# One table row per token instead of two, written in one piece; the next gather issued ahead of the scatter, six blocks ahead instead of five

## The diff under test

One row per token and both of its shares in that row. `table` shrinks from 4608 rows to 2304 (plus spare rows), in the order partition by partition, so that each partition's 18 rows lie in one run of 18,576 bytes, in the tile `xr` as in HBM. One DMA writes all of it, after the routing. The load of expert 3's weights stands behind it. A gathered row no longer tells its pair: VectorE derives `row = place >> 1` (what to gather) and a selector `choice` from the lowest bit of `place`, and per block picks the share with two small instructions (`pair`, `share_of`). The scatter's index is now `place`. So the ring buffer `xb` is free once the block is scaled; the gather waits for `y_out` of block n - 6 and stands ahead of the scatter. VectorE's `share` takes on the wait for the scatter of the block that used its `ys` buffer six blocks ago. The multiplication of `right` moves from GpSimd to VectorE, and `right` moves to another part of memory. `sums` gets the same partition order, which makes the runs of its final reads 9216 bytes long.

```diff
@@ def clear_table(sp, table, fill, filled):
-    spare = table[2 * T:2 * T + RING * P, :].rearrange("(b p) c -> p b c", p=P)
+    spare = table[T:T + RING * P // 2, :].rearrange("(b p) c -> p b c", p=P)
...
-            table_rows = table[0:2 * T, :].rearrange("(t p a) c -> p t a c", p=P, a=2)
+            table_rows = table[0:T, :].rearrange("(p t) c -> p t c", t=NT)
@@ def first_loads(sp):
             load_weights(sp, 0)
-            if not shared:
-                for a in range(2):
-                    sp.dma_start(table_rows[:, :, a, 0:D], x[:]).then_inc(table_in, 16)
             load_weights(sp, 1)
...
                 load_weights(sp, 2)
-                load_weights(sp, 3)
                 sp.wait_ge(rows_copied, 1)
                 sp.wait_ge(rows_marked, 1)
                 sp.wait_ge(routed, 1)
-                for a in range(2):
-                    sp.dma_start(table_rows[:, :, a, D:D + ROW - P], xr[:, a]).then_inc(table_in, 16)
+                sp.dma_start(table_rows, xr).then_inc(table_in, 16)
+                load_weights(sp, 3)
...
-                sp.dma_start(z[:, part], sums[0:2 * T, :].rearrange("(t p a) c -> p t a c", p=P, a=2)[:, part]).then_inc(sums_in[c], 16)
+                order = "(t p a) c -> p t a c" if shared else "(p t a) c -> p t a c"
+                sp.dma_start(z[:, part], sums[0:2 * T, :].rearrange(order, p=P, a=2)[:, part]).then_inc(sums_in[c], 16)
@@ GpSimd
-                pool.wait_ge(codes_set, 3)
-                pool.wait_ge(mask_set, 1)
-                for a in range(2):
-                    nc.gpsimd.tensor_tensor(right[:, a, :, 0, :], right[:, a, :, 0, :],
-                                            tiles[:].rearrange("p (t a) -> p t a", a=1).to_broadcast([P, NT, NB]), ALU.mult).then_inc(right_set, 1)
-                pool.wait_ge(table_in, 64)
+                pool.wait_ge(table_in, 16)
                 pool.wait_ge(placed, 1)
...
             def gather(n, u, q):
                 if q:
-                    pool.wait_ge(y_sent[u], 16 * q)
+                    pool.wait_ge(y_out, NS + n - R + 2)
                 nc.gpsimd.indirect_dma_start(out=xb[u][:], out_offset=None, in_=table,
-                                             in_offset=bass.IndirectOffsetOnAxis(ap=place[:, n:n + 1], axis=0)).then_inc(x_in[u], 16)
+                                             in_offset=bass.IndirectOffsetOnAxis(ap=row[:, n:n + 1], axis=0)).then_inc(x_in[u], 16)
+
+            def send_placed(n, u, q):
+                pool.wait_ge(y_out, NS + n + 2)
+                nc.gpsimd.indirect_dma_start(out=sums, out_offset=bass.IndirectOffsetOnAxis(ap=place[:, n:n + 1], axis=0),
+                                             in_=ys[u][:], in_offset=None).then_inc(y_sent[u], 16)
...
-                unrolled(NB, R, (0, send), (R - 1, gather))
+                unrolled(NB, R, (R, gather), (0, send_placed))
@@ ScalarE
-                nc.scalar.activation(xr[:, 0, :, 0:DB], x[:, :, P:D], ACT.Copy).then_inc(rows_copied, 1)
+                nc.scalar.activation(xr[:, :, 0:D], x[:], ACT.Copy).then_inc(rows_copied, 1)
@@ VectorE, prologue
-                for a in range(2):
-                    ins = nc.vector.tensor_scalar(right[:, a, :, 1, :], right[:, a, :, 0, :], codes[:, a:a + 1], None, ALU.mult)
-                ins.then_inc(mask_set, 1)
+                ch.link(nc.vector.tensor_scalar(held(1), held(0), codes[:, 0:1], None, ALU.mult))
+                TT(held(0), held(0), spread(tiles[:].rearrange("p a t -> p (a t)"), NB), ALU.mult).then_inc(right_set, 1)
...
-                nc.vector.tensor_copy(place[:], found[:, 0]).then_inc(placed, 1)
+                ch.link(nc.vector.tensor_copy(place[:], found[:, 0]))
+                nc.vector.tensor_scalar(row[:], place[:], 1, None, ALU.arith_shift_right).then_inc(placed, 1)
+                ch.link(nc.vector.tensor_scalar(which[:], place[:], 1, None, ALU.bitwise_and))
+                ch.link(nc.vector.tensor_copy(choice[:, :, 1], which[:]))
+                ch.link(nc.vector.tensor_scalar(choice[:, :, 0], choice[:, :, 1], -1.0, 1.0, ALU.mult, ALU.add))
@@ VectorE, rows_lo and share
+                if not shared:
+                    TT(pair[:, u, :], xb[u][:, 2 * P:], choice[:, bass.ds(n, 1), :].rearrange("p a k -> p (a k)"), ALU.mult).then_inc(paired, 1)
                 TT(xsl[:, u % 2], px[:, 0:2 * P].rearrange("p (c q) -> p c q", c=2), xsh[:, u % 2], ALU.subtract).then_inc(xl_done, 1)
+                if not shared:
+                    dve.wait_ge(paired, n + 1)
+                    TR(share_of[:, u:u + 1], pair[:, u, :], AX, ALU.add).then_inc(chosen, 1)
...
+                if not shared:
+                    dve.wait_ge(chosen, n + 1)
+                    if type(q) is not int or q > 0:
+                        dve.wait_ge(y_sent[u], 16 * q)
```

More of the change, by code:

```diff
@@ L886, in experts @@
         else:
[L887 to L893, removed]
+            N_X, N_L, N_R = NT * (ROW + DB), 2 * NT * P // 2, 2 * NT * 2 * NB
+            xr = spare[:, 0:N_X].rearrange("p (t c) -> p t c", c=ROW + DB)
+            left = spare[:, N_X:N_X + N_L].bitcast(F16).rearrange("p (a t q) -> p a t q", a=2, q=P)
+            right = w[:, 6:8].rearrange("p e c -> p (e c)")[:, 2 * COLS - N_R:].rearrange("p (a t k n) -> p a t k n", a=2, k=2, n=NB)
+            codes_i, codes = sb("codes_i", [P, 1], I32), sb("codes", [P, 1])
+            tiles_i, tiles = sb("tiles_i", [P, 2, NT], I32), sb("tiles", [P, 2, NT], F16)
             QB = -(-NB // RING)
@@ L898, in experts @@
             found, empty, place = sb("found", [P, 2, NB]), sb("empty", [P, NB]), sb("place", [P, NB], I32)
+            row, which, choice = sb("row", [P, NB], I32), sb("which", [P, NB], I32), sb("choice", [P, NB, 2])
+            pair, share_of = sb("pair", [P, R, 2]), sb("share_of", [P, R])
         xb = [sb(f"xb{u}", [P, ROW + DB]) for u in range(R)]
@@ L912, in experts @@
         h_out, h_back = sem("h_out"), sem("h_back")
-        iotas_set, codes_set, counted_set, table_in, mask_set, right_set, left_set, found_done, placed = (
-            sem(n) for n in ("iotas_set", "codes_set", "counted_set", "table_in", "mask_set", "right_set", "left_set", "found_done", "placed"))
+        iotas_set, codes_set, counted_set, table_in, right_set, left_set, found_done, placed, paired, chosen = (
+            sem(n) for n in ("iotas_set", "codes_set", "counted_set", "table_in", "right_set", "left_set", "found_done", "placed", "paired", "chosen"))
         h_done, g_done, t_done, y_done = (sem(n) for n in ("h_done", "g_done", "t_done", "y_done"))
@@ L996, in _ @@
             nc.gpsimd.memset(ones[:], 1.0)
-            last = xr.shape[3] - 1
-            for a in range(2):
-                nc.gpsimd.iota(xr[:, a, :, last:last + 1].bitcast(I32), pattern=[[2 * token[1], NT]], base=a, channel_multiplier=2 * token[0])
             if shared:
+                for a in range(2):
+                    nc.gpsimd.iota(xr[:, a, :, ROW - 1:ROW].bitcast(I32), pattern=[[2 * token[1], NT]], base=a, channel_multiplier=2 * token[0])
                 nc.gpsimd.tensor_copy(xr[:, 1, :, 0:D], x[:]).then_inc(rows_marked, 1)
@@ L1217, in _ @@
                 dve.wait_ge(counted_set, 1)
-                ch.link(TT(right[:, :, :, 0, :].rearrange("p a t n -> p (a t) n"), repeat(counted[:, 0:NB], 2 * NT), spread(pos_f[:, 0], NB), ALU.is_equal))
+                held = lambda k: right[:, :, :, k, :].rearrange("p a t n -> p (a t) n")
+                ch.link(TT(held(0), repeat(counted[:, 0:NB], 2 * NT), spread(pos_f[:, 0], NB), ALU.is_equal))
                 dve.wait_ge(codes_set, 3)
-                for a in range(2):
-                    ins = nc.vector.tensor_scalar(right[:, a, :, 1, :], right[:, a, :, 0, :], codes[:, a:a + 1], None, ALU.mult)
-                ins.then_inc(mask_set, 1)
+                ch.link(nc.vector.tensor_scalar(held(1), held(0), codes[:, 0:1], None, ALU.mult))
+                TT(held(0), held(0), spread(tiles[:].rearrange("p a t -> p (a t)"), NB), ALU.mult).then_inc(right_set, 1)
                 for a in range(2):
@@ L1268, in share @@
                 dve.wait_ge(y_done, NS + n + 1 + AHEAD)
-                nc.vector.tensor_scalar(ys[u][:], py[:, 0:D], xb[u][:, ROW + DB - 2:ROW + DB - 1], None, ALU.mult).then_inc(y_out, 1)
+                if not shared:
+                    dve.wait_ge(chosen, n + 1)
+                    if type(q) is not int or q > 0:
+                        dve.wait_ge(y_sent[u], 16 * q)
+                part = xb[u][:, ROW + DB - 2:ROW + DB - 1] if shared else share_of[:, u:u + 1]
+                nc.vector.tensor_scalar(ys[u][:], py[:, 0:D], part, None, ALU.mult).then_inc(y_out, 1)
             if shared:
@@ L1922, in build @@
         slots = nc.dram_tensor("slots", [NB * P, ROW], F32, kind="Internal").ap()
-        table = nc.dram_tensor("table", [2 * T + RING * P, ROW + DB], F32, kind="Internal").ap()
+        table = nc.dram_tensor("table", [T + RING * P // 2, ROW + DB], F32, kind="Internal").ap()
```

21 lines of the change are left out of this document (10 added, 11 removed).

## What the kernel has to compute

```python
x = _layernorm(hidden_states, ln_gamma, ln_beta)       # tokens: 2304 x 192
probs = jax.nn.softmax(tokens @ router_w, axis=-1)     # 8 experts
topw, topi = jax.lax.top_k(probs, TOP_K)               # the best 2
topw = topw / jnp.sum(topw, axis=-1, keepdims=True)
h = jax.nn.silu(jnp.einsum('td,edf->etf', tokens, w1)) # 192 -> 768
y = jnp.einsum('etf,efd->etd', h, w2)                  # 768 -> 192
out = jnp.einsum('te,etd->td', gates, y)               # gates: topw at topi, else 0
return residual + out
```

## Baseline

| | before |
|---|---|
| median of 3 runs (lowest to highest) | 1302.98 us (1301.89 to 1304.15) |
| the profiled execution: time / span | 1304.47 us / 1302.7 us |
| granted TensorE clock, mean share of full speed | 0.852 |
| PE, DVE, ACT, POOL busy (share of the span) | 913.7 (70%), 822.3 (63%), 567.1 (44%), 482.0 (37%) us |

### Its profile

The page is one execution under the profiler, slowest core; times in us unless marked ns, Lnnn a source line. Parts: engine busy times, 40 slices in busy tenths (PEclk is TensorE's granted clock), DMA queues, the critical chain, the costliest instruction groups (busy, mean ns, idle before and its releaser), DMA issues. The chain is left out here.

```text
span 1302.7 us, 25132 instructions
## 1 busy us (share of the span) xinstructions
PE 913.7 (70%) x8661; PEld 649.8 (50%) x8662; DVE 822.3 (63%) x1412; ACT 567.1 (44%) x1031; POOL 482.0 (37%) x502
## 2 busy tenths in 40 slices
PE   6878449258779999634778788878831567778870
PEld 6874235235546666422455555556730345666660
DVE  6968779767734454573398888889828553332325
ACT  2453100435523333334577777783642443333330
POOL 1133200437002222355565555565771233333331
PEclk9995659669989999965699988898965789999995
DMA  8406000226461222220000000000019531111115
GB/s 250 138 16 168 0 1 0 93 76 210 160 228 54 58 58 58 72 73 0 2 2 2 2 2 2 2 2 2 3 26 283 129 115 40 44 41 39 42 35 166
DMA packets 54844, 87.73 MB, mean 67 GB/s; under 512 B 17389, under 2 KB 45713, under 8 KB 52329
## 3 DMA queue, kind: packets, MB, share of 16 engines
q1 hardware_dynamic: 46560, 68.83, 18.3%
q0 software_dynamic: 7920, 17.72, 4.1%
q10 hardware_dynamic: 281, 0.04, 0.0%
HBM read 60.78 MB, written 25.39 MB: 66 GB/s over the span
## 5 line engine op out<-in xcount | busy, mean ns | idle before, releaser
L1032 POOL DMA_INDIRECT sums<-f_ys,f_xb x86 | 86.3, 1003 | 330.0 <-DVE f_ys L1270 330.0
L1260 DVE TENSOR_TENSOR f_gl<-f_pt,f_gh 128x512 f16<-128x512 f32 (+1 forms) x104 | 82.8, 796 | 120.4 <-ACT f_gh L1107 120.4
L1339 PE MATMUL f_py<-f_w,f_gh 128*128 (+1 forms) x1004 | 119.3, 248 | 6.5 <-DVE h L1265 4.7
L1254 DVE SCALAR_TENSOR_TENSOR f_g<-f_ph,f_act 128x512 f32<-128x512 f32 x61 | 42.1, 689 | 91.1 <-ACT f_act L1096 91.1
L1339 PEld LDWEIGHTS f_py<-f_w,f_gh 128*128 128x128 f16 x1004 | 88.9, 99 | 9.9 <-DVE f_gl L1260 4.9
L1869 POOL TENSOR_TENSOR at_qsl<-at_qs,at_qsh 128x864 f16<-128x864 f32 x32 | 58.3, 1822 | 83.0 <-ACT at_qsh L1699 65.7
L1096 ACT ACTIVATE f_act<-f_ph 128x512 f32<-128x512 f32 x61 | 36.4, 597 | 119.3 <-PE f_ph L88 119.0
L1350 PE MATMUL f_pt<-ident,f_g 128*128 128x128 f32 x502 | 74.1, 278 | 11.9 <-DVE f_gl L1260 11.9
L1088 ACT ACTIVATE f_xsh<-f_px 128x256 f16<-128x256 f32 x86 | 33.1, 384 | 107.0 <-PE f_px L1358 107.0
L1350 PEld LDWEIGHTS f_pt<-ident,f_g 128*128 128x128 f32 x502 | 62.5, 144 | 30.1 <-DVE f_g L1254 14.2
L1107 ACT ACTIVATE f_gh<-f_pt 128x512 f16<-128x512 f32 (+1 forms) x104 | 71.3, 685 | 14.2 <-PE f_pt L1350 14.2
(11 more groups left out here) (422 smaller groups left out, 2897.1 us busy)
## 6 DMA issues: line engine op xcount, KB each, us to landing
room<-in_f_w SPq DMA_DIRECT2D x9, 1408.0 KB, 7.1
pp_x<-in_x SPq DMA_DIRECT2D x18, 480.0 KB, 3.5
room<-in_f_w SPq DMA_DIRECT2D x6, 1344.0 KB, 7.3
f_xr<-sums SPq DMA_DIRECT2D x4, 1152.0 KB, 7.3
f_xb<-slots SPq DMA_DIRECT2D x43, 96.0 KB, 1.9
pp_wl<-in_tok_w SPq DMA_DIRECT2D x5, 720.0 KB, 14.6
table<-h SPq DMA_DIRECT2D x2, 1728.0 KB, 18.3
slots<-fill SPq DMA_DIRECT2D x5, 679.0 KB, 10.5
```

The lines of the kernel that those rows point to most:

```text
L1032: nc.gpsimd.indirect_dma_start(out=sums, out_offset=bass.IndirectOffsetOnAxis(ap=xb[u][:, ROW + DB - 1:ROW + DB].bitcast(I32), axis=0), in ...
L1260: TT(gl[:, u % 2], pt[:].rearrange("p (m q) -> p m q", m=nm), gh[:, u % 2], ALU.subtract).then_inc(gl_done, 1)
L1339: ins = nc.tensor.matmul(py[:, 0:D], a[:, v, k, :], w[:, e, o + k * D:o + (k + 1) * D], start=(j == 0 and k == 0), stop=(j == 2 and k == n ...
```

## Forecast, written ahead of the run

The last stage decides; its loop was bound by late gathered rows, not TensorE. Gains of 15.3 + 4.3 + 47.1 + 1.0 = 67.7 us from 1304.47 give 1236.8, less 1.5 to the median: forecast 1235 us, range 1226 to 1257.

## On the chip

Faster: a run takes 4.4% less time than it did.

| | before | changed |
|---|---|---|
| median (lowest to highest), 3 runs each | 1302.98 us (1301.89 to 1304.15) | 1244.84 us (1244.45 to 1246.95) |
| ratio, 95% interval | | 0.9558 (0.9536 to 0.958) |
| profiled span | 1302.7 us | 1242.7 us |

The range held; the forecast of 1235 was 10 us too low. First the window of the loop, from the transposes of block 8 to those of block 42, as in the earlier trace rows; then the wait of TensorE that is left in it.

The account below looks back on a forecast made before the run.

Parts of the forecast that it names:

- (a): Start of the last stage: table write in by 1002, first gather at 1002.0 plus 0.3 instead of 1017.66; minus 15.3 us.
- (b): First eight blocks, bound by VectorE: block 6 gathered earlier, `f_xsl` of block 7 at 1044.8; minus 4.3 us more.
- (c): Loop of 34 turns: rows never late, TensorE-bound turns of 4.15 us instead of 5.54; minus 47.1 us.
- (d): Tail: final reads in runs of 9216 bytes instead of 1536; minus 1.0 us.
- Rival 1: Loop: a turn keeps a longer gap, 4.76 us a turn, 1256 us; chance 0.14.
- Rival 2: Start: table write shares the way with expert 3's load and ends at 1009; 7 us later, 1242 us; chance 0.07.
- Rival 3: Loop: slower than before, gathers landing later or POOL's issues stretched; 1320 us at landings of 10.5 us; chance 0.03.
- Rival 4: Loop: rows were late for another reason, as the DMA engines' pace; only start and tail gains remain, 1287 us; chance 0.03.

Follow-up runs that it names:

- the increment: `pool.sem_inc(y_seen, 1)` put back between the scatter's wait and the scatter, on the changed kernel: 1246.92 us; with gathers of block n + 5 behind the scatter: 1295.49 us.
- five ahead: Changed kernel, but each GpSimd turn is again the scatter of block n, then the gather of block n + 5: 1278.99 us, ratio to before 0.976.

## Looking back

### Why the prediction was right in the whole, and where it missed

**(a) The start: −15.3 forecast, −14.7 measured** (first `f_xsl` 35.83 us into the stage instead of 50.5). The index ends the wait, the passes are of the short kind, and the first gather comes 31.05 us into the stage, 30.8 forecast. What I underrated was the write: I had it in by 1002, level with the index; it was in by 990.2.

**(b) The first eight blocks: −4.3 forecast, −1.9 measured** to the transposes of block 8, where (c) begins (−2.5 to block 7's `f_xsl`, the row of the forecast). Block 6's earlier gather did what I forecast: the split of expert 7 starts 5.8 us behind that of expert 6, 6.4 forecast, 12.2 before. The step that failed stands ahead of it: "That split started at 1048.90 and starts at 1048.9 - 15.3 + 1.5 = 1035.1". It moves the first blocks with (a) as if nothing new met them. From the first `f_xsl` to the split of expert 6 are 30.7 us, 28.4 forecast. Part (a) had moved the first gathers onto expert 4's load; holding that load brought block 8 forward by 3.1 us. That block 7's `f_xsl` came at 1045.19, "near 1045" as I had put it, is luck: the stage itself began 1.9 us earlier.

**(c) The loop: −47.1 forecast, −39.4 measured.** The rows are never late, the clock is 1.00 and TensorE is the bound, as forecast. The mis-sized term is the turn, 4.15 forecast, 4.38 measured, above my 4.30. I halved the 0.30 us gap of the earlier trace rows "since the first mixture's TensorE idles only 1.8 of 138.5 us". That reading failed: ends are modelled, and a transpose shown as 0.27 us, where the next starts 0.11 later, covers part of a gap. Without its gap the first mixture's turn is 3.80, not 3.96 us. The loop's end at every sixth block I did not see at all. Of the 39.4 us about 25 come from the sixth block of distance. The other 14 (8.8 of idle time, 5.2 of busy time, with the three turns at a lower clock) go with the increment, which cost 17.3 where it was put back with five ahead. With six ahead it costs nothing, so on the new table the distance alone gives the whole. Six ahead on the old table, where the gather has to wait for the scatter, was not run.

**(d) The tail: −1.0 forecast, −2.1 measured** (from block 42's transposes to the end 47.4 us instead of 49.55). The second addition's wait is gone and the reads land in 5.2 to 10.0 us instead of 5.9 to 11.2. That the longer runs do it was not tried.

Together −58.1 in the stage and −1.9 ahead of it, the 60.0 us between the spans; the terms missed by +0.6, +2.4, +7.7 and −1.1. Rival 1 (4.76 us a turn) was half right: a gap stays, and 4.38 lies between my 4.15 and its 4.76. Rival 2 is out by 10 us of slack. Rival 3 is out: gathers land in 2.7 to 7.6 us, median 2.8, and GpSimd issues one in 0.97 (median; up to 2.04 in the first blocks, 1.93 before). Rival 4 is out by the five-ahead kernel.

### What to carry to other kernels

When a loop waits for its rows, count the turns between their request and their use: one block more of lookahead was worth more than anything done to the order or to the cost of the request, and it made that cost free. To see whether an engine really is full, compare the starts of successive instructions with the same step where nothing is in the way, not the busy share. A stage that starts earlier meets other transfers: look for what is on its way at the new time.

### What the runs showed of the hardware

- A load of a register from memory in TensorE's queue leaves a gap of 0.27 us or more in the usual turn behind two transposes (0.22 us), and 0.24 us in the median behind 18 matmuls (1.49 us). None is seen behind four or six transposes (0.44 and 0.65 us).
- An increment of a semaphore ahead of an indirect DMA on GpSimd delays it by 0.54 us (0.82 instead of 0.28 behind the scaling).
- With five ahead, the 34 turns with 17 waits for gathers of up to 1.1 us ran at a granted clock of 1.00. With 20 waits of up to 2.0 us five turns had a mean of 0.72 to 0.74, at 1.2 instead of 2.4 GHz for part of them. The busy time grew by 8.0 us, nearly as much as the waits themselves (9.0).
- The same 2.4 MB land in 8.1 us in runs of 18,576 bytes and in about 18.7 us in 4608 runs of 768 and 264 bytes.
